# Leaving out TensorE's semaphore waits that its own earlier waits imply, in the first attention

**Profile.** One profiled execution on the slowest core, in us unless ns is written; L12 is line 12 of the kernel. 1 busy time (PEld: TensorE's weight loads), 2 busy tenths in 40 slices (PEclk: granted clock), 3 DMA queues, 4 the chain that ended last, 5 costly groups with the idle time before them and its releaser, 6 DMA issues. The chain is left out here.

```text
span 1715.3 us, 40917 instructions
## 1 busy us (share of the span) xinstructions
PE 1420.7 (83%) x15436; PEld 1010.6 (59%) x15436; DVE 1235.3 (72%) x3086; ACT 1116.1 (65%) x2453; POOL 214.6 (13%) x189
## 2 busy tenths in 40 slices
PE   1799999999999992680638898989889588899996
PEld 1467666766666762440625566566666366678884
DVE  6478888788788777678656898989888675334443
ACT  5467777777777763375236888888888452356663
POOL 4400000001000001200041000000000000034443
PEclk9999999999999997795857999999999588999998
DMA  4123232233222211000021121211100162112221
GB/s 143 52 69 109 83 96 90 81 105 95 97 93 93 72 56 56 1 0 0 1 78 40 49 82 42 82 42 33 33 17 11 32 226 63 47 30 45 48 49 23
DMA packets 64912, 105.72 MB, mean 62 GB/s; under 512 B 7433, under 2 KB 38898, under 8 KB 63570
## 3 DMA queue, kind: packets, MB, share of 16 engines
q1 hardware_dynamic: 58002, 94.83, 17.5%
q0 software_dynamic: 6720, 8.27, 2.9%
HBM read 68.88 MB, written 35.11 MB: 61 GB/s over the span
## 5 line engine op out<-in xcount | busy, mean ns | idle before, releaser
L1272 ACT ACTIVATE a_p<-a_s,a_nb 112x375 f32<-112x375 f32 x256 | 140.9, 598 | 26.2 <-DVE a_nb L1373 25.3
L294 PE MATMUL a_ps_o<-a_vh,a_pt 125*128 125x64 f16 (+1 forms) x1536 | 153.2, 183 | 3.0 <-ACT a_pt L1285 0.8
L1197 PE MATMUL a_ps_t<-ident,a_p 112*128 112x112 f32 x768 | 119.4, 288 | 40.0 <-ACT a_p L1272 39.5
L296 PE MATMUL a_ps_o<-a_vh,a_pt 125*128 125x64 f16 (+1 forms) x1536 | 151.3, 182 | 0.0
L295 PE MATMUL a_ps_o<-a_vl,a_pt 125*128 125x64 f16 (+1 forms) x1536 | 151.2, 182 | 0.0
L584 ACT ACTIVATE a_pt<-a_ps_t 125x336 f16<-125x336 f32 x256 | 102.7, 448 | 68.6 <-PE a_ps_t L515 68.0
L576 ACT ACTIVATE a_p<-a_ps_s,a_nb 112x375 f32<-112x375 f32 x256 | 143.8, 573 | 3.3 <-DVE a_scaled L667 3.3
L294 PEld LDWEIGHTS a_ps_o<-a_vh,a_pt 125*128 125x128 f16 x1536 | 133.8, 98 | 15.7 <-ACT a_pt L1285 7.4
L1364 DVE TENSOR_TENSOR a_s<-a_ps_s,a_mask 112x750 f32<-112x750 f32 x128 | 119.8, 936 | 26.2 <-PE a_ps_s L1187 21.1
L295 PEld LDWEIGHTS a_ps_o<-a_vl,a_pt 125*128 125x128 f16 x1536 | 131.2, 98 | 11.3
L1197 PEld LDWEIGHTS a_ps_t<-ident,a_p 112*128 112x128 f32 x768 | 81.4, 148 | 94.6 <-issue 80.1
(11 more groups left out here) (360 smaller groups left out, 4553.7 us busy)
## 6 DMA issues: line engine op xcount, KB each, us to landing
a_piece<-in_w SPq DMA_DIRECT2D x72, 256.0 KB, 3.1
split_weights<-a_pair SPq DMA_DIRECT2D x72, 256.0 KB, 3.4
w<-split_weights SPq DMA_DIRECT2D x8, 1024.0 KB, 6.1
a_ctx<-in_ctxT SPq DMA_DIRECT2D x16, 375.0 KB, 3.6
ctx<-a_cx SPq DMA_DIRECT2D x16, 375.0 KB, 4.3
a_cx<-ctx SPq DMA_DIRECT2D x16, 375.0 KB, 5.2
w1h<-split_weights SPq DMA_DIRECT2D x2, 1792.0 KB, 14.0
w1l<-split_weights SPq DMA_DIRECT2D x2, 1792.0 KB, 16.6
```

The source lines that it names most:

```text
L294: nc.tensor.matmul(out, wh, mh, start=(i == 0), stop=False)
L296: last = nc.tensor.matmul(out, wl, mh, start=False, stop=(i == n - 1))
L1197: mm = nc.tensor.matmul(ps_t[:, 2 * (g % 2) + i, t * S:(t + 1) * S], p32[:, g % 2, i, t * KV:t * KV + 128], ident32[0:S, 0:S], start=(t == ...
L1272: nc.scalar.activation(p32[:, g % 2, i, 0:NC], s2[:, g % 2, i, :], ACT.Exp, bias=nb[:, g % 2, i:i + 1], scale=-1.0).then_inc(exp_done, 1)
```

**Old kernel.**

| | before |
|---|---|
| median of three runs | 1716.51 us (1713.88 to 1717.43) |
| the profiled execution's own time | 1717.06 us |
| its span | 1715.3 us |
| PE busy | 1420.7 us (83%), 15436 matmuls |
| DVE busy | 1235.3 us (72%) |
| ACT busy | 1116.1 us (65%) |

**Reference program.**

```python
b, n, _ = x.shape
m = context.shape[1]
q = (x @ Wq).reshape(b, n, H, DH)
k = (context @ Wk * SCALE).reshape(b, m, H, DH)
v = (context @ Wv).reshape(b, m, H, DH)
scores = jnp.einsum('bihd,bjhd->bhij', q, k)
attn = jax.nn.softmax(scores, axis=-1)
out = jnp.einsum('bhij,bjhd->bihd', attn, v)
out = out.reshape(b, n, H * DH)
return out @ Wo + bo
...
x = x + jnp.tanh(g_xattn[0]) * _L0_xattn_ref(_layernorm(x, axis=-1), ctx_1024, ...)
```

**Modification.** A wait of PE is now issued only where the count that it asks for is above what PE's program has already waited for up to that place. `taken_so_far` works that out for `job_lo` from the number of jobs that stand before. In `transposes`, the wait on `exp_done` is kept only for the last pair, since `scores(g + 1)`, which comes first, waits for a count of 2g + 2. The waits on `o_ready` in `weighted_values` are replaced by an assertion. No instruction of another engine changes.

```diff
-                if name == "W":
+                if name == "W" and NUMBER["OT1", b] + 1 > i - 1:
                     pe.wait_ge(job_lo, NUMBER["OT1", b] + 1)
                 project(name, b, i % 2)
 
+            def taken_so_far(g, jobs_of_slot):
+
+                return len(FIRST) + sum(len(slot_jobs(j)) for j in range(g)) + jobs_of_slot - 2
+
             def scores(g):
                 b, p = divmod(g, NP)
-                pe.wait_ge(job_lo, max(NUMBER[f"K{p}", b], NUMBER[f"Q{p // 4}", b]) + 1)
+                needed = max(NUMBER[f"K{p}", b], NUMBER[f"Q{p // 4}", b]) + 1
+                if needed > taken_so_far(g, 0):
+                    pe.wait_ge(job_lo, needed)
                 wait(pe, exp_done, 2 * g)
...
             def transposes(g):
                 for i in range(2):
-                    pe.wait_ge(exp_done, 2 * g + i + 1)
+                    if g == G - 1:
+                        pe.wait_ge(exp_done, 2 * g + i + 1)
                     wait(pe, pt_lo, 2 * (g - 1) + i + 1)
...
                     pe.wait_ge(pt_lo, 2 * g + i + 1)
-                    if h == 0:
-                        pe.wait_ge(job_lo, NUMBER["V02", b] + 1)
-                        wait(pe, o_ready, 2 * b - 1)
-                    if h == 8:
-                        pe.wait_ge(job_lo, NUMBER["V12", b] + 1)
-                        wait(pe, o_ready, 2 * b)
+                    if h in (0, 8):
+                        needed = NUMBER["V02" if h == 0 else "V12", b] + 1
+                        if needed > taken_so_far(g + 2, len(slot_jobs(g + 2)[:1])):
+                            pe.wait_ge(job_lo, needed)
+                        assert b == 0 or NUMBER[f"OT{h // 8}", b - 1] < len(FIRST) + sum(
+                            len(slot_jobs(j)) for j in range(g + 2)) + 1
```

**Estimate beforehand.** TensorE was taken to bound the first attention. About 458 removed waits times about nothing, perhaps 5 ns each for a part, gave 0 to 3 us saved and a forecast of 1714.5 us, range 1703 to 1719.

**After the run.** The edit hardly moved the run time (-0.38%).

| | before | after |
|---|---|---|
| median, first comparison | 1716.51 us (7 runs) | 1709.87 us (7 runs) |
| ratio, 95% interval | | 0.9962 (0.9951 to 0.9974) |
| profiled execution, span | 1715.3 us | 1705.9 us |
| instructions | 40917 | 40493 |
| PE busy | 1420.7 us | 1413.3 us |

The account below looks back on a forecast made before the run.

Parts of the forecast that it names:

- met waits are free: At TensorE's transposes of OT and weighted values, waits already met cost nothing that can be seen in the trace.
- perhaps 5 ns each for a part of them: Possible price of some of the about 458 removed TensorE waits in the first attention, within 0 to 3 us saved.
- 0 to 3 us: Total saving forecast in the first attention: 458 removed waits times about nothing, perhaps 5 ns each for a part.
- the gaps around scores: 0.08 us too much ahead of scores and of transposes, put down to the matmul changing between 128 and 64 rows.
- the rival reading: The 0.08 us gaps are doubled waits: 2 x 128 give back 20 us, 1696 us; a good part given some chance.
- a lower clock: First attention: denser TensorE work lowers the granted clock by 1% over 560 us, to 1722 us; chance of slower 0.08.
- Every place keeps one real wait: At TensorE's places with removed waits, one real wait stays and no true dependence goes; no size given.
- The more likely verdict, within 0.2%: Whole kernel's time stays within 0.2% of before, chance 0.58; faster by over 0.2% had 0.34.

Follow-up runs that it names:

- the part in transposes alone: Against the kernel before, transposes wait on exp_done only at the last pair, scores unchanged; 1715.22 us, ratio 0.9998 (0.9987 to 1.0009).

**Why the prediction was partly right.**

**The main cause.** The first attention became 4.2 us shorter (594.5 to 590.3 us from the first scores to the last) because the wait that TensorE really stops at now rides on the matmul. Before, an already met wait had that seat, and the real one was an instruction of its own, with which the matmul started 0.09 us later after the release (0.15 us after the end of ScalarE's exponentials, against 0.06). This is shown: with every wait kept and only the order of the two turned in scores and transposes, a batch took 36.73 us, as with the change, against 36.98 before, and the kernel 0.9975 (0.9965 to 0.9985) of its time. Why it costs 0.09 us more when it stands alone is not shown; the traces give the order and the times.

**Right: met waits are free.** The prediction read from the trace that waits already met cost nothing that can be seen. A met wait put back ahead of scores cost 0.09 us at the one place where TensorE also stopped, and nothing at the two where it did not. All 984 separate wait instructions of the program before could stay without loss once the order was turned in scores and transposes. The "perhaps 5 ns each for a part of them", which made up the 0 to 3 us, had no row behind it and is not seen: with 127 instructions taken out ahead of scores, or all kept and turned, a batch took the same 36.80 us.

**Right: the gaps around scores are not waits.** It put the 0.08 us ahead of scores and ahead of the transposes down to the change between 128 and 64 rows, and not to the doubled waits. The gaps stayed (0.26 and 0.25 us from start to start after the change, 0.25 and 0.25 before), so the 20 us that the rival reading promised did not come. The change of rows as their cause is argued, not shown, as no run changed it.

**Not seen: a lower clock.** As the strongest way to slower, the prediction named a denser stream of matmuls that would bring the granted clock down in this stage. TensorE did get denser, 119.07 us busy of 120 against 118.54, and the clock stayed at 1.00. That the one brings down the other was the author's guess, which no row shows.

**Wrong: the step from "met waits are free" to "0 to 3 us".** The sum took the number of removed waits times the price of a met one. It never asked what the removal does to the wait that stays. "Every place keeps one real wait" was true, and that wait got cheaper. A batch has eight slots, one for each pair of heads. The term left out was three scores in each batch (of slots 1, 5 and 6) that really wait for the exponentials, at 0.09 us each. To this comes the stop at `pt_lo`, the transposed weights' low halves, in the transposes of slot 4, worth 0.064 us. Slot 6 gives 0.086 us back: its job OT0 (transposes of the finished output) waits for VectorE to write the normalised output, and that write sets the time there, however soon the scores started. From the step between the scores of neighbouring slots, slots 0, 4, 5 and 6 change by 0.091 + 0.153 + 0.088 - 0.086 = 0.246 us a batch, where the 0.153 of slot 4 holds both kinds of stop. The fourteen batches between the first and the last give 3.5 us, the first 0.3 and the last 0.4, together 4.2. The rows to see it by were there: TensorE's weight loads ahead of scores stood idle 46 times between 80 and 640 us, for 26.2 us in all. The profile named VectorE for it, which counts up `job_lo` (projection results are split), although that count had been met long before, which should have raised the question which of the two waits had really ended last. The range (1703 to 1719 us) held the 1709.87 us, and that was partly luck: by its own sum the prediction reached down to 1713.5 us only, and what stretched the range further was the chance given to the gaps around scores, which gave nothing. The more likely verdict, within 0.2%, did not come true in the first comparison (0.38% faster); the second gave 0.19%.

**What is scatter.** The first comparison gave 6.6 us, the second of the same two kernels 3.2 us (ratio 0.9981, 0.9969 to 0.9994), and the stage accounts for 4.2 and 4.1 us. In the second, at equal mean granted clock, the kernels differ by 4.3 us (an estimate from a straight line through the 35 times, 3.1 to 5.4), which is what the stage gives. The rest is put down to how often the granted clock stands at 0.50 for a while in later, untouched stages: the second attention took 436.6 us at a mean clock of 0.93 before, 431.8 us at 0.95 after and 438.3 us at 0.92 with the part in transposes alone. No further gain outside the first attention is shown. Whether the change moves those clock drops in a regular way stays open, as one trace per kernel does not tell.

**What to carry to other kernels.**

Where a place has more than one wait, look in the trace which of them is on the instruction itself and which stands alone in front. Here it was the first in the program that stood on the weight load, at the 127 scores and the 254 transposes that had two, with the order turned as without. Putting the one that ends last first took a batch from 36.98 to 36.73 us. On this kernel's TensorE, a met wait cost nothing by itself, and a separate wait cost 0.06 to 0.09 us, and only where the engine really stopped. So count the real stops of the bounding engine, not the waits, and expect part of the gain to be given back at the next real wait. One such place is left here: the job OT0, which transposes the finished output, stops at its wait on `o_ready` in all ten batches read, still as a separate wait behind a met one, and starts 0.15 us after the write that it waits for. By the 0.09 us that the turned order gave at scores, turning it there too would be worth up to 1.4 us over sixteen batches; this is an estimate, and no run made that edit.

**What the runs showed that was not expected.**

- Order alone is worth 0.25 us in 36.98 (0.7%) of this stage, with the same instructions. Seen the other way, 127 instructions less ahead of scores gave the same 36.80 us a batch as the turned order with all of them.
- The profile put a wait down to the semaphore that rode on the matmul, though it had been met: 46 waits on DVE's `a_vl` before became 48 on ACT's `a_p` after, for nearly the same time (26.2 and 25.1 us).
- The second attention, unchanged in every kernel, took between 431.6 and 438.3 us in the traces, more than the whole effect of the change. A gain of 4 us in one stage is read from the steps of that stage, which repeat to 0.02 us, and hardly from the kernel's time.
- The stage as a whole can still mislead. With the met wait put back at three places, it took 590.6 us, hardly more than the 590.3 of the kernel after, though each batch behind the first was 0.10 us longer. Its first batch alone was 1.2 us shorter (45.01 against 46.21), and the mean granted clock between 50 and 90 us was 0.96 there against 0.87.
